# V's bias moved into the output's bias rows, and K's weights loaded in fp32 by SyncE's queue

## What was changed

V's projection no longer adds a bias. Instead, in block 6, `wout` is multiplied once by V's bias spread over 16 heads (`bias_cols`, `bias_build`), which gives 16 bias rows for the output, in a high and a low part; the output's own bias follows as two rows. The ones matrix of the output's bias matmul is replaced by `rhoT`, the transpose of the per head and token ratio (sum of weights / denominator), which VectorE computes in `context`. For that `rho` there is one more TensorE transpose of 128x128 for each tile of 128 tokens, into a `psF` bank, and a copy out. K's weights are loaded in eight fp32 pieces by SyncE's queue; ScalarE casts the first half's four pieces, GpSimd the second half's. V's weights are issued behind GpSimd's casts, the rails' weights, `wq` and `wout` behind waits. In blocks 9 to 14 VectorE applies the second LayerNorm tile before it works on the last mask, `tc` follows directly, and the residual comes behind both. A few steps in the TensorE, VectorE and ScalarE orders of blocks 0, 1 and 8 change places.

```diff
 def proj(k, w, b, i, jj, first=False):
     for db in range(DB):
+        if first and db % 2 == 0:
+            t.wait_ge(S["a_wk"], db // 2 + 1)
...
 def proj_v(b, j, part):
-        if b == 0 and j == 0:
-            t.wait_ge(S["a_hi"], 1)
-            t.wait_ge(S["dlo"], 16)
...
-        t.matmul(ps[:, :], ones[:, :], biasrows[:, oh * 512:oh * 512 + 512],
-                 start=False, stop=True).then_inc(S["p_v"], 1)
+        m.then_inc(S["p_v"], 1)
...
 def outp(a, j, part):
-        t.matmul(ps[:, :], ones[:, :], biasrows[:, 1024 + oh * 512:1536 + oh * 512],
+        t.matmul(ps[:, :], rhoT[tt][:, :], biasrows[:, oh * 512:oh * 512 + 512],
...
+def bias_build():                                  # TensorE, in block 6
+    t.wait_ge(S["dwo"], 16)
+    t.wait_ge(S["v_bs"], 1)
+    t.wait_ge(S["v_rb"], 4)
+    for oh in range(2):
+        for db in range(DB):
+            m = t.matmul(psX[:, oh * 512:oh * 512 + 512], lnt[0][:, db * 128:db * 128 + 128],
+                         wout_bf[:, db * 1024 + oh * 512:db * 1024 + oh * 512 + 512],
+                         start=(db == 0), stop=(db == DB - 1))
+    m.then_inc(S["p_bw"], 1)
...
 def tc(a, c):                                      # TensorE
+    f_bank(("TR", a, c), "v_tr", 2 * (a - NC) + c + 1)
     t.wait_ge(S["v_ctx"], 6 * (a - NC) + 3 * c + 3)
+    t.transpose(psFt[F_BANK["TR", a, c]][:, 0:128], rho[c][:, :], eye_bf[:, :])
...
 def tc(a, c):                                      # VectorE
+    v.tensor_copy(rhoT[c][:, :], psFt[F_BANK["TR", a, c]][:, 0:128]).then_inc(S["v_tr"], 1)
...
 def context(a, c, g):                              # VectorE
     v.reciprocal(dnm[:, 6:6 + nh], dnm[:, 0:nh])
     v.drain()
+    v.tensor_tensor(AP(rho[c], h0, [[128, 128], [32, 3], [1, nh]]),
+                    AP(ps, 64, [[512, 128], [0, 3], [65, nh]]),
+                    AP(dnm, 6, [[12, 128], [0, 3], [1, nh]]), op=ALU.mult)
...
 for b in range(NC + 1, NB - 1):                    # VectorE
     key_sums(a, 0, ks + 1)
+    ln1_apply(b + 1, 1)
+    mask(a, 1, 1)
+    tc(a, 0)
     if k >= 0:
         out_resid(k)
-    mask(a, 1, 1)
-    ln1_apply(b + 1, 1)
-    tc(a, 0)
...
+def wk_cast(q):                                    # ScalarE
+    a.wait_ge(S["dk0%d" % q], 16)
+    a.copy(AP(wk_bf, 2 * q * 1024, [[DB * 1024, 128], [1024, 2], [1, 512]]),
+           AP(wkf[0], q * 1024, [[4096, 128], [512, 2], [1, 512]])).then_inc(S["a_wk"], 1)
+
+wk_cast(0)
+wk_cast(1)
 ln1_rstd(0)
+wk_cast(2)
+wk_cast(3)
...
 for tt in range(2):                                # SyncE
     s.dma_start(xl[tt][:, :], tok(x_carry, tt)).then_inc(S["dxl%d" % tt], 16)
+for q in range(4):
+    wk_load(0, q)
...
+for tt in range(2):
+    s.dma_start(xt[tt][:, :], tok(x_carry, 2 + tt)).then_inc(S["dxa%d" % tt], 16)
+for q in range(4):
+    wk_load(1, q)
...
-for j in range(2):                                 # GpSimd
-    g.dma_start(AP(wk_bf, j * 512, [[DB * 1024, 128], [1024, 8], [1, 512]]), ...)
+for q in range(4):
+    g.wait_ge(S["dk1%d" % q], 16)
+    g.tensor_copy(AP(wk_bf, 2 * q * 1024 + 512, [[DB * 1024, 128], [1024, 2], [1, 512]]),
+                  AP(wkf[1], q * 1024, [[4096, 128], [512, 2], [1, 512]])
+                  ).then_inc(S["g_wk"], 1)
+    if q == 1:
+        g.dma_start(AP(wv_bf, 0, [[DB * 1024, 128], [1024, 8], [1, 512]]), ...)
```

More of the change, by code:

```diff
@@ L47 @@
     "p_tl", "a_tl", "p_rb", "v_rb", "p_ra", "a_ge", "p_cp", "v_oa", "v_sf", "v_sm", "a_rf", "v_nmf",
-    "a_ap", "v_fin",
+    "a_ap", "v_fin", "dbv", "v_bs", "p_bw", "v_bw", "v_tr",
 )
@@ L138, in f_order @@
     if b == NB:
-        return [("KS", a, 0)]
+        return [("KS", a, 0), ("TR", a, 0), ("TR", a, 1)]
     if b == 0:
@@ L146, in f_order @@
     if b == NC:
-        return ([("NK", b, 0)] + [("MK", b, u) for u in range(4)] + [("KS", a, 0), ("NQ", b, 0),
-                ("BQ", b, 0), ("BQ", b, 1), ("MQ", b, 0), ("MQ", b, 1)])
+        return ([("NK", b, 0), ("MK", b, 0), ("MK", b, 1), ("KS", a, 0), ("MK", b, 2),
+                ("MK", b, 3), ("NQ", b, 0), ("BQ", b, 0), ("BQ", b, 1), ("MQ", b, 0), ("MQ", b, 1)])
     if a > NC:
-        o += [("BQ", a, 0), ("BQ", a, 1), ("MQ", a, 0), ("MQ", a, 1)]
+        o += [("BQ", a, 0), ("BQ", a, 1), ("TR", a - 1, 1), ("MQ", a, 0), ("MQ", a, 1)]
     if inner:
@@ L159, in f_order @@
     if b == NB - 1:
-        return o + [("NQ", b, 0), ("KS", a, 0), ("BQ", b, 0), ("BQ", b, 1), ("MQ", b, 0), ("MQ", b, 1),
-                    ("BQ", b, 2), ("BQ", b, 3), ("MQ", b, 2), ("KS", a, 1), ("MQ", b, 3)]
+        return o + [("NQ", b, 0), ("KS", a, 0), ("BQ", b, 0), ("TR", a, 0), ("BQ", b, 1), ("MQ", b, 0),
+                    ("MQ", b, 1), ("BQ", b, 2), ("BQ", b, 3), ("MQ", b, 2), ("KS", a, 1), ("MQ", b, 3),
+                    ("TR", a, 1)]
     if own or a >= 0 and b < NC or inner:
@@ L164, in f_order @@
     if inner and own:
-        o += [("KS", a, 1)]
+        o += [("TR", a, 0), ("KS", a, 1)]
     if own:
@@ L174 @@
 F_BANK = {u: i % 2 for i, u in enumerate(F_USE)}
+F_BANK["TR", NB - 1, 1] = 1
 def v_count(b, j):
@@ L209, in build_nc @@
     bqkv_c = dram_in("bqkv_c", (128, 16))
-    bvo_row = dram_in("bvo_row", (1, 2 * DM))
+    bo_row = dram_in("bo_row", (1, DM))
+    bv_c = dram_in("bv_c", (128, 8))
     woutT = dram_in("woutT", (DM, DM))
@@ L240, in build_nc @@
         diagmask_bf = sb("diagmask_bf", (128, 128), BF16)
-        biasrows = sb("biasrows", (128, 2 * DM), BF16)
-        ones = sb("ones", (128, 128), BF16)
+        biasrows = sb("biasrows", (128, DM), BF16)
+        rho = [sb("rho0", (128, 128), BF16), sb("rho1", (128, 128), BF16)]
+        rhoT = [sb("rhoT0", (128, 128), BF16), sb("rhoT1", (128, 128), BF16)]
+        bvc = sb("bvc", (128, 8), F32)
         onec = sb("onec", (128, 1), BF16)
@@ L272, in build_nc @@
         xt = [sb("xt0", (128, DM), F32), sb("xt1", (128, DM), F32)]
+        with nc.sbuf_tensor("bo_f", [1, DM], F32) as bo_f, \
+             nc.sbuf_tensor("bo_hi", [1, DM], BF16) as bo_hi, \
+             nc.sbuf_tensor("bo_lo", [1, DM], BF16) as bo_lo:
+            pass
         ai = [sb("ai0", (128, DM), F32), sb("ai1", (128, DM), F32)]
@@ L290, in build_nc @@
             psPt = [psPt0, psPt1, psPt2]
+        with nc.psum_tensor("ps_below3", [128, 3 * 512], F32), \
+             nc.psum_tensor("psFt0", [128, 1024], BF16) as psFt0, \
+             nc.psum_tensor("psFt1", [128, 1024], BF16) as psFt1:
+            psFt = [psFt0, psFt1]
         psB = es.enter_context(nc.psum_tensor("psB", [128, 2048], F32))
@@ L300, in build_nc @@
         wv_bf = sba("wv_bf", (128, DB * 1024), BF16)
+        with nc.sbuf_tensor("wkf0", [128, 4096], F32) as wkf0, \
+             nc.sbuf_tensor("wkf1", [128, 4096], F32) as wkf1:
+            wkf = [wkf0, wkf1]
         wq_bf = sba("wq_bf", (128, DB * 1024), BF16)
@@ L415, in tl, with proj @@
                 turn(bank, lnt[k % 2]).then_inc(S["p_tl"], 1)
-            def proj(k, w, b, i, jj):
+            def proj(k, w, b, i, jj, first=False):
                 for db in range(DB):
+                    if first and db % 2 == 0:
+                        t.wait_ge(S["a_wk"], db // 2 + 1)
                     c = db * 1024 + (2 * i + jj) * 128
@@ L433, in proj_k @@
                             t.wait_ge(S["a_tx"], 2 * (b - NC - 1))
-                    if b == 0 and i == 0:
-                        t.wait_ge(S["dwk0"], 16)
                     if b == 0 and i == 2:
-                        t.wait_ge(S["dwk1"], 16)
-                m = proj(P_BANK["K", b, i], wk_bf, b, i, jj)
+                        t.wait_ge(S["g_wk"], 4)
+                m = proj(P_BANK["K", b, i], wk_bf, b, i, jj, first=(b == 0 and i == 0 and jj == 0))
                 if jj:
@@ L456, in proj_v @@
                         t.wait_ge(S["dwv%d" % oh], 16)
-                    if b == 0 and j == 0:
-                        t.wait_ge(S["a_hi"], 1)
-                        t.wait_ge(S["dlo"], 16)
                 ps = psP[P_BANK["V", b, j]]
                 for db in range(4 * part, 4 * part + 4):
-                    t.matmul(ps[:, :], xT[b % 2][:, tt * 1024 + db * 128:tt * 1024 + db * 128 + 128],
-                             wv_bf[:, db * 1024 + oh * 512:db * 1024 + oh * 512 + 512],
-                             start=(db == 0), stop=False)
+                    m = t.matmul(ps[:, :], xT[b % 2][:, tt * 1024 + db * 128:tt * 1024 + db * 128 + 128],
+                                 wv_bf[:, db * 1024 + oh * 512:db * 1024 + oh * 512 + 512],
+                                 start=(db == 0), stop=(db == DB - 1))
                 if part:
-                    t.matmul(ps[:, :], ones[:, :], biasrows[:, oh * 512:oh * 512 + 512],
-                             start=False, stop=True).then_inc(S["p_v"], 1)
+                    m.then_inc(S["p_v"], 1)
             def norm_k(b, h, halves):
@@ L559, in scores @@
                     t.wait_ge(S["v_A"], k)
+                else:
+                    t.wait_ge(S["v_bw"], 1)
                 t.wait_ge(S["v_fq"], 4 * (a - NC) + 2 * h + 2)
```

(111 more changed lines are left out.)

4 lines of the change are left out of this document (removed), and 1 row of the table SEMS.

## What the kernel has to compute

```python
qkv = x @ w_qkv.T + b_qkv                      # x (4, 4096, 1024) after LayerNorm; 16 heads of 64
q, k, v = jnp.split(qkv, 3, axis=-1)
qf, kf = features(q), features(k)              # 64 features a head
ctx = jnp.einsum('bhtf,bhtfd->bhtd', qf, cumsum(kf (x) v))
den = jnp.maximum(jnp.einsum('bhtf,bhtf->bht', qf, cumsum(kf)), 1e-06)
out = (ctx / den[..., None]) @ w_out.T + b_out
x = x + layernorm(out)
x = x + layernorm(ffn(layernorm(x)))           # 1024 -> 16384 (rails, gelu) -> 1024
```

## Where the time went without the edit

| | us |
|---|---|
| median of 3 runs | 1507.45 (1507.35 to 1508.64) |
| the profiled execution, its time | 1507.09 |
| its span on the slowest core | 1505.5 (other cores from 1499.9) |
| TensorE busy | 1427.2 (95%) |
| VectorE busy | 757.3 (50%) |
| ScalarE busy | 684.0 (45%) |
| chain that ended last | TensorE 76%, VectorE 5%, ScalarE 5%, DMA 3% |

### Its profile

One profiled execution on the slowest core, in us unless ns is written; L12 is line 12 of the kernel. 1 busy time (PEld: TensorE's weight loads), 2 busy tenths in 40 slices (PEclk: granted clock), 3 DMA queues, 4 the chain that ended last, 5 costly groups with the idle time before them and its releaser, 6 DMA issues.

```text
span 1505.5 us, 26769 instructions; the slowest of 8 cores (1499.9 to 1505.5 us)
## 1 busy us (share of the span) xinstructions
PE 1427.2 (95%) x9723; PEld 750.4 (50%) x9864; DVE 757.3 (50%) x1173; ACT 684.0 (45%) x1059; POOL 63.2 (4%) x103
## 2 busy tenths in 40 slices
PE   4899989999999889999999999999999999999997
PEld 4577766666667434444444444444444444444443
DVE  5466547888776767533333333333333333333676
ACT  3677767777777545422222222222222222222446
POOL 2000000000000011000000000000000000000000
PEclk9999999999999999999999999999999999999999
DMA  9921102332224755333303303113023033032244
GB/s 175 186 71 57 58 29 79 106 106 90 77 83 97 131 181 196 126 57 56 57 0 57 51 6 56 30 28 56 11 46 57 1 56 57 0 57 47 87 147 168
DMA packets 46575, 114.25 MB, mean 76 GB/s; under 512 B 4177, under 2 KB 8401, under 8 KB 46417
## 3 DMA queue, kind: packets, MB, share of 16 engines
q0 software_dynamic: 31440, 69.51, 24.0%
q1 hardware_dynamic: 15010, 43.02, 8.5%
HBM read 129.59 MB, written 26.21 MB: 103 GB/s over the span
## 4 chain that ended last, share of the span: by engine, by line
PE 76%; DVE 5%; issue 5%; ACT 5%; DVEq 4%; DMA 3%; ACTq 1%; POOL 0%; POOLq 0%
PE psB L975 54%; PE psP L420 7%; PE psP L462 4%; PE psP L601 3%; PE psZ L950 3%; DMA xt<-x_own 1%; DVEq L1014 1%; PE psPt L392 1%; DMA wk_bf<-wqkvT 1%; ACT eK L1585 1%; DMA wc<-wcT 1%; ACT sK L1586 1%; DVE pk L1070 1%; DVEq L1134 1%; ACTq L1567 1%
## 5 line engine op out<-in xcount | busy, mean ns | idle before, releaser
L975 PE MATMUL psB<-wc,h 128*128 128x512 bf16 x4003 | 900.1, 379 | 10.4 <-issue 2.9
L975 PEld LDWEIGHTS psB<-wc,h 128*128 128x128 bf16 x4096 | 389.5, 98 | 484.6 <-issue 34.7
L1478 DVE TENSOR_TENSOR oacc<-oacc,psB 128x1024 f32<-128x1024 f32 x236 | 288.1, 1221 | 530.1 <-PE psB L975 530.1
L1664 ACT ACTIVATE h<-psZ 128x1024 bf16<-128x1024 f32 x127 | 129.9, 1023 | 598.1 <-PE psZ L950 598.0
L420 PE MATMUL psP<-xT,wk_bf 128*128 128x256 bf16 x1024 | 126.6, 276 | 9.2 <-DMA wk_bf<-wqkvT 7.0
L462 PE MATMUL psP<-wv_bf,xT 128*128 128x512 bf16 x488 | 126.9, 384 | 5.3 <-ACT va L1603 2.4
L1666 ACT ACTIVATE h<-psZ 128x1024 bf16<-128x1024 f32 x127 | 129.3, 1018 | 0.0
L420 PEld LDWEIGHTS psP<-xT,wk_bf 128*128 128x128 bf16 x1024 | 99.1, 99 | 25.6 <-issue 10.6
L601 PE MATMUL psP<-wout_bf,ctxT 128*128 128x512 bf16 x239 | 63.9, 388 | 7.0 <-DVE ctxT L1050 2.5
L1522 ACT ACTIVATE zK<-psP,bqkv_sb 128x256 bf16<-128x256 f32 x128 | 52.9, 470 | 32.0 <-PE psP L420 31.4
L462 PEld LDWEIGHTS psP<-wv_bf,xT 128*128 128x128 bf16 x512 | 45.9, 99 | 43.2 <-issue 6.2
(11 more groups left out here) (160 smaller groups left out, 1104.9 us busy)
## 6 DMA issues: line engine op xcount, KB each, us to landing
wc<-wcT POOLq DMA_DIRECT2D x32, 1024.0 KB, 13.7
xl<-x_own SPq DMA_DIRECT2D x16, 512.0 KB, 4.3
ao_dr<-ao SPq DMA_DIRECT2D x32, 256.0 KB, 2.2
ai<-ao_dr POOLq DMA_DIRECT2D x16, 512.0 KB, 5.9
xt<-x_own POOLq DMA_DIRECT2D x16, 512.0 KB, 5.1
x_dr<-xt POOLq DMA_DIRECT2D x16, 512.0 KB, 3.3
y_out<-oacc SPq DMA_DIRECT2D x15, 512.0 KB, 3.8
xl<-x_carry SPq DMA_DIRECT2D x14, 512.0 KB, 5.1
```

The source lines that it names most:

```text
L975: m = t.matmul(psB[:, c:c + 512], hb[st % 3][:, cc * 512 + tt * 128:cc * 512 + tt * 128 + 128], wcb[grp % 2][:, cc * 1024 + oh * 512:cc * ...
L1478: v.tensor_tensor(acc, acc, part, op=ALU.add).then_inc(S["v_oa"], 1)
L1664: a.activation(hb[st % 3][:, b * 2048:b * 2048 + 1024], ps[:, 0:1024], AF.Gelu)
```

## Expected

TensorE was taken to bound about 57 to 500 us. About 6 us net from V's bias (12 - 3.5 - 1.2 - 1.5) plus 4 us at the start made 10, 9.5 booked: 1498 us, range 1492 to 1504.

## Measured

Change in run time: +0.53%.

The changed kernel took 1516.49 us (median of 4 runs, 1515.02 to 1517.61) beside 1508.05 us of the kernel before: a ratio of 1.0053, 95% interval 1.0041 to 1.0065, some 8 us slower. The median of the kernel before includes one slow run of 1573.76 us, which the ratio leaves out. The profiled execution took 1516.48 us, its slowest core spans 1514.3 us.

A forecast was written before the change was run, and what follows sets the result against it.

The forecast's parts named there:

- the new route of K's weights at the start: Start up to 57 us: K's weights in fp32 on SyncE's queue let K start sooner, gaining 4 us.
- moving V's bias: Behind 57 us: 12 us of dropped matmuls less 3.5, 1.2 and 1.5 us of added work, net about 6 us.
- K starts at 15.5 us instead of 19.3, which gives 4 us: Start: K begins at about 15.5 us, and the ScalarE chain up to 57 us moves along, 4 us.
- the landing of x and K's first half within 12 us: Start: in fp32 the 1 MB of x and 2 MB of weights land in about 12 us.
- the two queues' average shares: Loads: casting queue 69.51 MB for 24.0% of the engines' time, SyncE's 43.02 MB for 8.5%, 1.7 times as much a share.
- The rest of the step: Start: after the loads land, LayerNorm's chain behind two casts on ScalarE sets K's start, at about 15.5 us.
- the strongest way to a slower kernel: Before 57 us: K's second half and V's weights come some ten microseconds later, about 1511 us; slower given 0.06.
- from 57 to 500 us TensorE sets the pace, so 54 dropped matmuls give 12 us: From about 57 to 500 us: TensorE stage; about 54 dropped bias matmuls at 0.22 us each save 12 us.
- the ratio's work lies in VectorE's free time and costs, with its transposes, 2.7 us: VectorE's some 10 us mostly in free time, 1.5 us charged for the last blocks; sixteen transposes cost 1.2 us.
- the matmuls that build the bias rows: TensorE: sixteen added 128x512 matmuls build the bias rows once, at 0.22 us each, costing 3.5 us.
- the moved LayerNorm applies: The moved LayerNorm applies were counted as nothing.

## Afterwards

### Why the prediction was wrong

Some 10 us were forecast to be won: 4 by the new route of K's weights at the start, 6 by moving V's bias. The route lost 8 us instead, and the bias part came to about nothing.

**The main cause.** The kernel became 8 us slower because of the way K's weights are now loaded at the start. With K's weights loaded as before and the rest of the change kept, it took 1507.66 us beside 1507.6 us of the kernel before; with the whole change, 1516.49 us. Two stalls make the loss, one behind the other. The 4 KB load of the output's bias had been put behind four x tiles and K's eight pieces on SyncE's queue and landed 12.5 us after its issue, and ScalarE stood 8.1 us for it, ahead of work that K needs; issuing that load early brought the ratio from 1.0053 to 1.0034. Then GpSimd's casts held up VectorE, which the first stall had mostly covered; giving those casts to ScalarE brought it from 1.0034 to 1.0009 (0.9998 to 1.0019), which is not clear of nothing. With both gone the first V matmul was back at 42.9 us (42.2 before the change, 50.2 after it).

**Forecast: K starts at 15.5 us instead of 19.3, which gives 4 us.** Wrong: K started at 19.8 us in both. The term that failed is the landing of x and K's first half within 12 us, taken from the two queues' average shares: the pieces of K landed from about 10.5 to 18 us. The shares were compared by the byte (SyncE's queue moved 1.7 times as much for a share), but a weight lands as 4 bytes on SyncE's queue and as 2 on the casting queue: half of K is four pieces of 512 KB on the one and one load of 1024 KB on the other. By the weight 1.7 shrinks to about 1 (0.87 if all that the casting queue moves were cast weights), an estimate from the same rows, and no gain could be read from them. All queues together did land more, 226 GB/s over the first 45 us for 180 before, but in these bytes. The second pair of x tiles was issued on the same queue from 6 to 10 us; what it cost K's pieces was not tried alone. The rest of the step was seen rightly: LayerNorm's chain, which before had been done ahead of the weights (the first transposed x was copied at 11.6 us), stood behind two casts on ScalarE. With the second piece there at 14.3 us its rstd came at 15.3 us, and transposes and copies took it to 19.7 us.

**Forecast, as the strongest way to a slower kernel: SyncE's queue lands K's second half, and V's weights behind it, some ten microseconds late.** The direction was named, the cause not. K's and V's later pieces were indeed issued later, but nothing waited for them once the bias load and GpSimd's casts were out of the way. What the prediction missed is the small load at the end of the same queue, and who waits for it: it names neither that load nor ScalarE's wait for it. A page of the Trainium skill, DMA: Bandwidth & Descriptors, says under "Queues, rings and completion order" that on each DMA engine descriptors are taken in ring order; the trace agrees in so far as 4 KB behind the bulk loads took 12.5 us from issue to landing.

**GpSimd's casts got no term in the forecast.** They were not free while VectorE worked: beside them an operation of 128x3 elements that took 0.16 us with the casts on ScalarE took 1.00 us, and another lasted 2.79 us, beside GpSimd's issue of a load and two casts, and ended when the casts ended. The Trainium skill, SBUF — State Buffer, says under "Who interferes with whom" that VectorE in a two-port mode and GpSimd hold one pair of ports for a whole instruction and "the other **fully blocks** (not throttle)". The trace agrees that one waits for the other's whole instruction, with 2.79 us for the operation beside 2.03 us of casts; in which mode VectorE ran, no row shows. These stalls also cost TensorE its clock: between 25 and 50 us the granted clock was 0.80 on the slowest core for 1.00 before, and 8 K matmuls took 1.86 us for 1.03; with the bias load early it was 0.86 to 1.00 on the eight cores, with ScalarE casting as well 1.00 on all.

**Forecast: from 57 to 500 us TensorE sets the pace, so 54 dropped matmuls give 12 us.** The price of one matmul was right, its worth was not. The kernel before with V's bias matmul dropped and nothing else changed won 5.1 us (3.2 to 7.2). Up to the first Q matmul most of TensorE's time came back (3.6 us); from there to the last V matmul, with 7.0 us of matmuls dropped, 1.9 us. There TensorE was busy 288.57 of 301.40 us (96%), but between its matmuls it depends on work of VectorE and ScalarE: the freed time turned into waits for the context product (2.7 us), V's evictions (1.7 us) and LayerNorm's tiles (1.2 us more).

**Forecast: the ratio's work lies in VectorE's free time and costs, with its transposes, 2.7 us.** Wrong by more than half: leaving out its products, transposes and copies won 6.3 us. In the blocks up to the last V matmul, where only the transposes had been charged, it cost 2.6 us. The product of 0.18 us stands ahead of the context's own product, for which TensorE waited 4.3 us between the first and the last Q matmul, against 2.2 without the ratio's work. Behind the last V matmul, where 1.5 us had been booked, some 1.8 us lie.

**What adds up.** Dropped matmuls -5.1, ratio +6.3, and about +2.5 for the matmuls that build the bias rows, for which 3.5 had been forecast (from the first V to the first Q matmul the change took 142.3 us, the kernel with the matmuls merely dropped 139.8), come to +3.7 us. The change without its new weight route measured about nothing, between 2.4 us quicker and 5.7 us slower, so the sum may stand as it is. Whether the moved LayerNorm applies, counted as nothing, gained something on top was not tried alone and is not shown: TensorE waited 3.7 us for LayerNorm's tiles before and not at all after, but its wait for Q's evictions rose from 0.8 to 4.1 us at the same time, with the ratio's work or without it, and not where only V's bias matmuls were dropped.

### What to carry to other kernels

Before moving a load to another queue, list everything behind it on that queue and find, for each, the engine that waits for it and what stands behind that wait in its program: here the wait for 4 KB cost 3 to 4 us. Before comparing two queues by their bytes, ask what one element counts on each. Time freed on an engine that is 96% busy need not shorten the kernel, since the engine may wait for the others in its place; dropping the work alone shows that in one run. And a cast given to GpSimd need not be free beside VectorE's work: here it cost 3.8 us.

### What the runs showed of the hardware

- Beside GpSimd's casts of 128x1024 from fp32 to bf16 (1.04 us each alone), VectorE's operations of 128x3 elements, which alone take 0.16 to 0.17 us, took 1.00 us, and 2.79 us where GpSimd's issue of a load ran beside it too. Two casts beside VectorE's LayerNorm pair took 3.01 us, and the pair 2.25 for 1.54.
- After 5.9 us without work TensorE ran 16 transposes and then 24 matmuls of 256 columns at about half speed (1.86, 1.73 and 1.71 us for eight), 2.7 us more than at the upper clock's 0.88 or so for eight.
